# Dealing the PSUM banks of the first group's tiles anew, and two waits around them

### What is the reference?

```python
# x (2, 2048, 512); Wx, Wh (512, 512); w1 (2048, 512); w2 (512, 2048)
xW = jnp.einsum('ntd,dh->nth', x, Wx) + b
h_t = jnp.tanh(xW[:, t] + h_prev @ Wh)              # scan over t
s = jnp.maximum(jnp.max(x), EPS) / 255.0            # quant_act_uint8
q = jnp.clip(jnp.round(x / s), 0.0, 255.0) * s
h = jax.nn.relu(quant_linear(hs, w1, b1))           # first layer
return x + quant_linear(h, w2, b2)                  # second layer
```

### Which lines change?

Tile 9 is made in bank 6 instead of 1, tile 10 in 1 instead of 6, tiles 11 and 12 in 2 and 3 instead of 4 and 5, tiles 13 and 14 in 4 and 5 instead of 2 and 3, and tile 15 in 6 instead of 0. TensorE waits for the tanh of the eleventh correction before tile 9, and for that of the twelfth behind tile 12 instead of before tile 10. The column is turned and the seams are counted at the same places between the tiles as before (behind tiles 12 and 14).

```diff
-FIRST_BANK = (0, 1, 2, 3, 0, 1, 2, 3, 0, 1, 6, 4, 5, 2, 3, 0)
+FIRST_BANK = (0, 1, 2, 3, 0, 1, 2, 3, 0, 6, 1, 2, 3, 4, 5, 6)
...
-            unchecked_products(BESIDE_FIX[FIXED][1], 10 * KT)
+            pe.wait_ge(fixed_ready, 2 * (FIXED - 1))
+            unchecked_products(BESIDE_FIX[FIXED][1], 13 * KT)
             pe.wait_ge(fixed_ready, 2 * FIXED)
-            unchecked_products(10 * KT, 13 * KT)
             turn_stat(1, ROW_BANK)
             unchecked_products(13 * KT, 15 * KT)
             count_seams(0, 4)
```

### What does the profiler show before the change?

How to read it: one execution, slowest core, us unless ns; L and a number is a source line. 1 busy time by engine, 2 the same in 40 slices (tenths; PEclk the granted TensorE clock), 3 DMA queues, 4 the chain that set the end, 5 groups by cost and what they waited for, 6 DMA issues and landing times. The chain is left out here.

```text
span 473.6 us, 9117 instructions
## 1 busy us (share of the span) xinstructions
PE 463.0 (98%) x3334; PEld 357.1 (75%) x3334; DVE 339.0 (72%) x566; ACT 258.8 (55%) x477; POOL 99.1 (21%) x69
## 2 busy tenths in 40 slices
PE   8999999999999999999998899999999999999997
PEld 3588888888999999999965344444444468888886
DVE  2789965467454455455777899888778889988885
ACT  0325454555333333233289778888885999934420
POOL 2833381220000000000000000000000475565660
PEclk9999999999999999999999999999999999999999
DMA  8983522110248100000000057750000585999962
GB/s 290 387 305 128 216 103 89 30 62 1 55 100 165 34 1 0 0 0 1 1 1 1 3 233 302 308 226 0 0 0 0 179 290 178 343 342 385 412 258 106
DMA packets 38465, 65.54 MB, mean 138 GB/s; under 512 B 19088, under 2 KB 19744, under 8 KB 34848
## 3 DMA queue, kind: packets, MB, share of 16 engines
q1 hardware_dynamic: 37760, 64.04, 38.3%
q10 hardware_dynamic: 576, 1.05, 0.7%
q0 software_dynamic: 96, 0.01, 0.0%
HBM read 39.93 MB, written 20.97 MB: 129 GB/s over the span
## 5 line engine op out<-in xcount | busy, mean ns | idle before, releaser
L718 POOL TENSOR_SCALAR arena<-arena,bq 128x512 f32<-128x512 f32 x32 | 58.2, 1834 | 305.0 <-DVEq L2031 276.1
L958 PE MATMUL bank<-arena,w_words 128*128 128x512 f16 (+1 forms) x512 | 113.4, 379 | 3.1 <-issue 2.6
L1349 ACT ACTIVATE arena<-bank,bq,s_bits 128x512 f32<-128x512 f32 (+1 forms) x130 | 91.5, 753 | 23.7 <-PE bank L958 18.0
L958 PEld LDWEIGHTS bank<-arena,w_words 128*128 128x128 f16 x512 | 49.2, 98 | 61.0 <-issue 3.6
L1908 DVE TENSOR_REDUCE hid_parts<-arena 128x1 f32<-128x1024 f32 x60 | 71.0, 1215 | 14.4 <-ACT arena L1349 14.0
L1489 ACT ACTIVATE arena<-arena,s_hid_inv 128x1024 uint16<-128x1024 f32 x56 | 59.4, 1138 | 20.2 <-DMA arena<-spill 20.2
L779 PE MATMUL bank<-arena 128*128 (+1 forms) x512 | 63.5, 277 | 0.0
L787 PE MATMUL bank<-arena 128*128 (+1 forms) x512 | 62.5, 275 | 0.0
L779 PEld LDWEIGHTS bank<-arena 128*128 128x128 f32 x512 | 59.7, 192 | 0.6 <-issue 0.4
L787 PEld LDWEIGHTS bank<-arena 128*128 128x128 f32 x512 | 59.7, 192 | 0.0
L742 PE MATMUL bank<-arena,w_words 128*128 128x256 f32 x224 | 53.3, 382 | 0.0
(11 more groups left out here) (119 smaller groups left out, 442.2 us busy)
## 6 DMA issues: line engine op xcount, KB each, us to landing
spill<-arena SPq DMA_DIRECT2D x12, 1024.0 KB, 3.9
arena<-spill SPq DMA_DIRECT2D x12, 1024.0 KB, 9.4
arena<-w SPq DMA_DIRECT2D x8, 1024.0 KB, 5.1
arena<-x_t SPq DMA_DIRECT2D x32, 256.0 KB, 3.7
y_t<-arena SPq DMA_DIRECT2D x30, 256.0 KB, 5.2
arena<-x_t SPq DMA_DIRECT2D x7, 1024.0 KB, 8.5
arena<-wx SPq DMA_DIRECT2D x4, 256.0 KB, 5.2
arena<-x_t ACTq DMA_DIRECT2D x4, 256.0 KB, 5.6
```

The lines of the kernel that those rows point to most:

```text
L718: nc.gpsimd.tensor_scalar(xb(n)[:, d], xb(n)[:, d], bq2[:, d:d + 1], None, ALU.add).then_inc(xb_ready, 1)
L958: return nc.tensor.matmul(bank[:, at, :], w1t[:, k, f * P:(f + 1) * P], states_in, start=(k == 0), stop=(k == KT - 1))
L1349: return nc.scalar.activation(out[:, cols], bank[:, at, cols], ACT.Identity, bias=bq1[:, f:f + 1], scale=s1_bits[:, f:f + 1])
```

### What were the times without the change?

| what | us |
|---|---|
| time, median of 3 | 475.63 |
| the profiled execution's own time | 475.45 |
| its span in the trace | 473.6 |
| TensorE matmul busy | 463.0 (98%) |
| VectorE busy | 339.0 (72%) |
| ScalarE busy | 258.8 (55%) |
| GpSimd busy | 99.1 (21%) |

### Faster or slower?

The kernel needs nearly the same time, 0.49% less.

The kernel after takes 472.92 us (median of 5 runs, 472.41 to 473.55) against 475.56 us for the kernel before (5 runs). The medians lie 2.6 us apart; the ratio that the comparison gives is 0.9951 with a 95% interval of 0.9939 to 0.9963, so 2.3 us (1.8 to 2.9) are won. A second comparison on another occasion (6 runs of the kernel after, 11 of the kernel before) gave 0.9934 (0.9916 to 0.9952).

A forecast was written before the change was run, and what follows sets the result against it. TensorE was taken to bound the kernel, busy 463.0 of 473.6 us; removing its two bank waits, 0.50 + 1.58 = 2.1 us, gave 475.63 - 2.1 = 473.5 us, range 472.6 to 474.9.

The forecast's parts named there:

- The tenth tile's wait: Before the tenth tile: TensorE's 0.50 us wait for bank 1 goes with bank 6; banks 1, 2, 3 bring no wait.
- The sum of the idles: Tenth tile's wait and the wait between the groups: 0.50 + 1.58 = 2.1 us won, travelling to the end.
- The quantised input "fits closely": Start of second group: VectorE makes its input by 266.42 us or earlier; TensorE would arrive at about 266.5.
- ScalarE comes to the second group by about 269.6 us: Second group: ScalarE arrives by about 269.6 us instead of 270.5, drains pairs in 1.45 us and catches up.
- The stop of 1.05 us at the flag, kept: Behind four tiles of the second group: TensorE still stands 1.05 us for the flag, unchanged by the change.
- Nothing given back later: Rest of the kernel: no later TensorE wait over 1.2 us, transfers started by progress, so the gain reaches the end.
- The way to the other side: Second layer: spilled tiles don't come earlier by as much, costing TensorE some 3 us, 476.6 us; chance of slower 0.04.

The follow-up runs named there:

- three profiled kernels with the last tile in bank 0: Kernel before, 475.56 us; that kernel with only tiles 9 and 10 changing banks, 474.5 us; kernel after with tile 15 back in bank 0, 474.42 us.
- six executions with it in bank 6: Kernel after twice; it with the twelfth tanh awaited before tile 9, twice; that plus a fulfilled wait, 472.59 us; kernel before with tiles 11 to 15 rebanked, 472.86 us.
- one kernel whose flag came 1.5 us later than in the kernel after: Kernel after with VectorE quantising before reading the column, seams counted between the second group's pairs, one more product beside the eleventh correction: 476.37 us, 1.0019.
- another, whose flag came 3.5 us later: Kernel after with the column turned behind tile 14 instead of 12 and seams counted between the second group's two pairs: 473.26 us, 0.9966.

### Why was the prediction right, and what it missed?

Forecast were 473.5 us and 2.1 us won. Measured were 472.92 us and 2.3 us (1.8 to 2.9) in one comparison, and in another a ratio of 0.9934, which is 3.1 us (2.3 to 4.0). The forecast lies inside the first interval and just below the second. In the traces 2.67 us are won, in a second execution of the same kernel 3.67.

**The main cause** of the gain is the bank of the first group's last tile. Before, TensorE stood 1.58 us until ScalarE had drained that tile from bank 0, where the second group starts. Without that stop the trace is 1.75 us shorter there, of 2.67 us in all. With only this tile put back into bank 0 the stop was back (1.59 us) and the kernel took 474.42 us, 0.9989 of the kernel before. With the banks of tiles 11 to 15 changed alone it took 472.86 us, 0.9958.

**The tenth tile's wait.** The prediction said that the 0.50 us for which TensorE stood before the tenth tile (tile 9) go, and that no wait on banks 1 to 3 replaces them. The trace shows tiles 8 to 12 without a break. With the banks of tiles 9 and 10 changed alone, the way from the last correction to the matmul that turns the column of maxima was 0.67 us shorter. On the clock that part can't be seen (474.5 us, ratio 0.9995, 0.9981 to 1.0008), so it rests on the trace.

**The sum of the idles.** The prediction added 0.50 and 1.58 us. Each was 0.17 us too small, because the profile counts idle time from the modelled end of a matmul (0.38 us behind its start) while the next one can start after 0.217 us. The two together gave 0.67 + 1.75 = 2.42 us; 0.20 us more came from the stop at the flag, below, and 0.05 us lie behind it.

**The quantised input "fits closely".** Right, and it is the new limit: before the second group the weight loads stand 0.18 us for it, the matmuls not at all. With the column turned 2 tiles later TensorE stood 1.43 us for it.

**ScalarE comes to the second group by about 269.6 us.** Wrong, without harm: it began that pair at 267.76 us, after 0.28 us of waiting for TensorE only. The prediction doesn't say where its 269.6 comes from; it is what comes out if the 2.02 us that ScalarE stood there in the kernel before are kept, and those were a wait for TensorE, which went with TensorE's own stop.

**The stop of 1.05 us at the flag, kept.** Behind the first four tiles of the second group TensorE reads a flag and branches over the repair, and the prediction kept the 1.05 us for which it stood there. This is where the forecast is low. The stop isn't a constant: in the kernel after it was 0.84 us in one execution and none in another, and that alone is the 1.00 us between the two traces. In the three profiled kernels with the last tile in bank 0 it was 1.02 to 1.23 us. In six executions with it in bank 6 and nothing else changed around the flag it was 0 to 0.84 us, 0.5 on average (0.84, 0, 0.52, 0.16, 0.78, 0.71; the 0.16 is the excess of that row over even spacing). But with the flag read one pair sooner, also in bank 6, it was 1.34 and 0.61 us, so that the bank shortens it isn't shown. Where there is a stop, it ends 2.5 to 3.0 us behind the start of a fetch of instructions. In the three with bank 0 the fetch started 2.0 us behind the second group's start, in the six from 1.8 us behind to 0.8 us ahead of it; the fetch may come earlier because TensorE's sequencer is no longer held before the second group, but no run shows it. If the stop is 0.6 us shorter on average, an estimate from these few executions, the traces would give 2.4 + 0.6 = 3.0 us. The one comparison measured 2.3 us, the other 3.1.

**Nothing given back later.** Right: from the end of that stop to the last stretch of matmuls both traces need the same 195.5 us. Four executions, of three other variants, had one more wait of 0.6 us for VectorE in the second layer and needed 196.3 us. One of these variants, with TensorE waiting for the last tanh before tile 9, had it in one execution and not in the other.

**The way to the other side**, 3 us lost to the transfers of spilled tiles, did not come. ScalarE waited 20.7 us for them instead of 20.2, and TensorE did not notice:

```profile
ACT arena L1489 <- DMA arena<-spill: 20.7, 8, 6.8
```

Left open: what makes the fetch earlier in one execution than in another of the same kernel, by 2.3 us, and why TensorE stood 3.03 us when VectorE quantised first, though with a still later flag it did not stop.

### What carries over to other kernels?

Where work for the next stage starts in a buffer that the last piece of this stage still holds, renumbering is worth the whole drain: give the last pieces the buffers that the next stage wants last, and look which buffers stand empty longest. Then ask at once what the next limit is; here it was an input that had been ready just in time, and delaying it by two tiles cost 1.36 of the 2.42 us that the trace had won. A short idle of TensorE costs its own length plus the tail of the matmul before it (0.16 us here). The stop behind the branch was 0.84 us in one execution of a kernel and none in another of the same, so a single profile doesn't tell its price.

### What did the runs show of the hardware?

- At a branch that skips code on TensorE there was a stop of anything from none to 1.34 us, in kernels with much the same code around it and even in the same kernel (0.84 us and none), and 3.03 us in one kernel whose flag came 1.5 us later than in the kernel after; in another, whose flag came 3.5 us later, there was none. Without the branch and the code it skips there was one fetch fewer on the instruction queue (19 instead of 20).
- TensorE's matmuls of 128x512 follow each other every 0.217 us while the profile gives each 0.38 us, so an idle that it shows is 0.16 us shorter than what the idle costs: removing idles of 0.50 and 1.58 us won 0.67 and 1.75 us.
- Putting one more matmul beside the eleventh correction, quantising first and counting later, all in one kernel, came with a lower mean granted clock in ten of twelve runs, 0.993 to 0.996 instead of 1.0, and these runs took about 2.5 us longer than the other two. The profiled execution had the full clock, so no row shows where it fell, and which of the edits did it wasn't tried.
